# A four-layer graph network on one core: raw rows gathered from the first load on, the last layer without its relation table, PSUM operands and on-chip carries

**Profiler page.** The page is one execution under the profiler, slowest core; times in us unless marked ns, Lnnn a source line. Parts: engine busy times, 40 slices in busy tenths (PEclk is TensorE's granted clock), DMA queues, the critical chain, the costliest instruction groups (busy, mean ns, idle before and its releaser), DMA issues. The chain is left out here.

```text
span 5214.5 us, 29259 instructions
## 1 busy us (share of the span) xinstructions
PE 1381.8 (26%) x5965; PEld 649.7 (12%) x5965; DVE 2573.3 (49%) x6949; ACT 1058.4 (20%) x3112; POOL 3722.9 (71%) x3641
## 2 busy tenths in 40 slices
PE   7000000000000000000577788888847200000000
PEld 3000000000000000000233333333315100000000
DVE  4444433334355555555358777887768222222223
ACT  2000000000000000000257677777744100000000
POOL 0777777776777777776777777777723577777776
PEclk9555555555555555555789898898868655555555
DMA  6222222221122322222135545545433211111111
GB/s 239 73 73 73 72 73 73 73 74 55 48 84 76 84 76 83 76 79 60 52 102 187 197 168 197 192 173 196 170 146 117 73 50 54 50 54 50 54 50 45
DMA packets 186876, 511.78 MB, mean 98 GB/s; under 512 B 69783, under 2 KB 72986, under 8 KB 176824
## 3 DMA queue, kind: packets, MB, share of 16 engines
q1 hardware_dynamic: 68824, 381.39, 19.5%
q0 software_dynamic: 117856, 128.36, 10.8%
HBM read 183.80 MB, written 325.51 MB: 98 GB/s over the span
## 5 line engine op out<-in xcount | busy, mean ns | idle before, releaser
L178 POOL DMA_INDIRECT AR<-xt,Si x1664 | 1746.0, 1049 | 507.2 <-issue 501.4
L454 DVE SCALAR_TENSOR_TENSOR AR<-AR,gf 128x64 f32<-128x64 f32 x1662 | 475.1, 286 | 1486.9 <-DMA AR<-y,I 785.9
L178 POOL DMA_INDIRECT AR<-y,R x832 | 857.2, 1030 | 367.4 <-issue 238.3
L178 POOL DMA_INDIRECT AR<-y,I x832 | 788.4, 948 | 336.2 <-issue 238.6
L996 PE MATMUL ps<-AR,WLR 128*128 128x512 f32 x1248 | 668.4, 664 | 0.0
L1152 DVE SCALAR_TENSOR_TENSOR AR<-AR,gf 128x390 f32<-128x390 f32 x780 | 485.5, 622 | 174.8 <-ACT AR L1138 153.3
L1138 ACT ACTIVATE AR<-AR 128x64 f32<-128x64 f32 x1664 | 501.6, 353 | 0.0
L1003 ACT ACTIVATE AR<-ps 128x512 f32<-128x512 f32 x624 | 374.9, 601 | 131.4 <-PE ps L996 129.1
L352 PE MATMUL ps<-AR 128*98 128x64 bf16 x832 | 80.1, 271 | 1021.0 <-DVE AR L346 1021.0
L797 PE MATMUL ps<-AR,ones 128*128 128x384 f32 (+1 forms) x6 | 3.7, 757 | 1231.0 <-DVE AR L758 1231.0
L650 DVE TENSOR_TENSOR AR<-AR 128x1024 f32<-128x1024 f32 x52 | 64.8, 1246 | 443.5 <-DMA AR<-xt,Si 443.5
(11 more groups left out here) (268 smaller groups left out, 2398.4 us busy)
## 6 DMA issues: line engine op xcount, KB each, us to landing
s<-AR SPq DMA_DIRECT2D x52, 3168.0 KB
s<-AR SPq DMA_DIRECT2D x104, 512.0 KB, 2.7
AR<-xd SPq DMA_DIRECT2D x104, 512.0 KB
s<-AR SPq DMA_DIRECT2D x52, 528.0 KB, 3.2
xd<-AR SPq DMA_DIRECT2D x52, 512.0 KB, 3.7
AR<-xt,Si POOLq DMA_INDIRECT x1664
y<-AR SPq DMA_DIRECT2D x24, 1024.0 KB, 3.9
AR<-y,R POOLq DMA_INDIRECT x832
```

The costliest lines, as they stand in the source:

```text
L178: g.indirect_dma_start(out=o, out_offset=None, in_=table, in_offset=bass.IndirectOffsetOnAxis(ap=idx, axis=0)).then_inc(S[sem], 16)
L454: v.scalar_tensor_tensor(out=buf[:, j, :], in0=buf[:, j - 1, :] if j else prev[:, CH - 1, :], scalar=gf[:, c * CH + j:c * CH + j + 1], in1 ...
```

**Timings so far.**

| | before |
|---|---|
| median of three runs | 5215.3 us (5211.81 to 5219.03) |
| profiled execution, its own time | 5216.39 us |
| its span in the trace | 5214.5 us |
| busy: POOL | 3722.9 us, 71% of the span |
| busy: DVE | 2573.3 us, 49% |
| busy: PE (matmul) | 1381.8 us, 26% |
| busy: ACT | 1058.4 us, 20% |

**Reference program.**

```python
x = layernorm(x + L0(x))   # sum over edges of x[src] @ w[type16]            (16 relations)
x = layernorm(x + L1(x))   # cosine attention, softmax over a node's edges
x = layernorm(x + L2(x))   # 6-head GATv2: leaky_relu(gl[src]+gr[dst]) . att, softmax, mean over heads, bias, selu
x = layernorm(x + L3(x))   # below
msg = coeff[etypes][:, :, None] * feat[src][:, None, :]          # 2 bases, 8 relations
agg = segment_sum(msg, dst)
h = agg.reshape(n, 2 * 64) @ W.reshape(2 * 64, 64) + h_bias + feat @ loop_weight
```

**Modification.**

1. The first `FR = 5` chunks of layer 0 are gathered as raw rows of `x`, from the first load on; DVE, PE and ACT apply the relation weights to them afterwards. Chunks 5 to 51 still come from the table y0. The ring of buffers has 8 places, not 4.
2. Layer 3 has no table: rows of the normalized features (`xt3`) are gathered, each is multiplied by its two basis coefficients (128 columns), the prefix sum runs on 128 columns, and W is applied to the node sums at the end. Loop products are moved beside the gathers.
3. The carries of layers 0 and 3 are applied by a one-hot matmul; their gather, add and scatter are gone.
4. Some DVE operands now lie in PSUM: the histogram's ramps, layer 1's filled rows and weights, layer 2's weights and carry, layer 3's coefficients.
5. The histogram runs two chunks per gathered chunk and the node rows are made before the last chunk; layer 2's maxima are mended beside its last steps; its logits end in another order, with three PSUM banks.
6. The stage between layers 2 and 3 is pipelined differently, and ACT makes half of one product. GpSimd's far branches are taken ahead of the node stages.

The diff, cut to its core:

```diff
+FR = 5
+N0 = 8
+        def raw_chunk_g(e, c, sem):
+            for j in range(CH):
+                gather(ring0(c)[:, j, :], x, Si[:, c * CH + j:c * CH + j + 1], sem)
+        def raw_spread_v(e, c):                      # one row into four masked copies
+            v.tensor_tensor(Z0[:, c % 2, :]..., bc(ring0(c).unsqueeze(2), ...), bc(oa0[...]...), ALU.mult)
+        def raw_turn_t(e, u):                        # u: 4 edge columns, 20 of them
+            for i in range(8):
+                m = t.transpose(PS[2 + i // 4][...], Z0[...], ident[:])
+        def raw_products_t(e, u):
+            for i in range(4):
+                for k in range(2):
+                    m = t.matmul(PS[YB[u % 2][i // 2]][...256 columns...], zT0[...], WAB[:, k, :], start=(k == 0), stop=(k == 1))
+        def raw_pick_v(e, u):
+            for b in range(1, RA):
+                for h, (o, y, m_) in enumerate(raw_out(u, b)):
+                    v.copy_predicated(o, m_, y).then_inc(S["rc"], 1)
...
             v.tensor_tensor(ohh, bc(dhi[:, ch * CH:(ch + 1) * CH].unsqueeze(2), [P, CH, 98]),
-                            bc(hi98.unsqueeze(1), [P, CH, 98]), ALU.is_equal).then_inc(S[f"hoh{min(k, 1)}"], 1)
+                            bc(hip.unsqueeze(1), [P, CH, 98]), ALU.is_equal).then_inc(S[f"hoh{min(k, 1)}"], 1)
...
-        def mend_linear_g(e, L, st):
-            stored_all(e, L, NBUF)
-            gather(fr0, st[:], fixg[:], "rowg")
-            e.wait_ge(S["fr"], 1 * (L + 1))
-            scatter(st[:], fr0, fixs[:], "rows")
+        def carried0_t(e, q):
+            t.matmul(PS[q][:, 0:GN * D], KH[:], TL0[:, q, :], start=True, stop=True).then_inc(S["pmd"], 1)
...
         def px2(e, c):
-            Sv, pe_ = s2v(c), p2v(c)
+            Sv = s2v(c)
+            pe_ = pw2[:, 0:H * CH].rearrange("p (h j) -> p h j", h=H)      # pw2 = PS[5]
...
+        def basis_chunk_g(e, c):
+            for j in range(CH):
+                gather(buf[:, j, :], xt3, Si[:, c * CH + j:c * CH + j + 1], ...)
+        def basis_chunk_v(e, c):
+            ... OH3, PR3, CW3: the 16 edges' two coefficients
+                m3c.then(lambda: v.tensor_tensor(cur[:, k:k + n, :]..., bc(buf[...]...), bc(CW3[...]...), ALU.mult))
+                for j in range(k, k + n):
+                    v.scalar_tensor_tensor(out=cur[:, j, :], in0=cur[:, j - 1, :] ..., in1=cur[:, j, :], ...)   # 128 columns
...
+            e.wait_ge(S["si"], 16)
+            raw_chunk_g(e, 0, "g_0")
             e.wait_ge(S["flag"], 1)
...
+            for c in range(1, FR):
+                raw_chunk_g(e, c, f"g_{c}")
             for i in range(4):
                 e.wait_ge(S[f"ys{i}"], 16 * len(range(i, (NL + 1) // 2, 4)))
-            for c in range(NCH):
-                linear_chunk_g(e, 0, y0, I0, c)
+            for c in range(FR, NCH):
+                linear_chunk_g(e, y0, I0, c)
```

More of the change, by code:

```diff
@@ L17 @@
 R3 = 8
+NBS = 2
 H = 6
@@ L354, in hist_t, with hists, carries_v, carries_t @@
             m.then_inc(S[f"hpe{min(k, 1)}"], 1)
+        def hists(c):
+            return range(2 * (c - FR), min(2 * (c - FR) + 2, NCH))
+        kq, kl = sm[:, 15:16], sm[:, 16:17]
+        ramps = arena(6300, P)
+        upto = arena(6500, P)
+        def carries_v(e, c):
+            c.hold()
+            v.tensor_scalar(ramps, ident[:], pf, None, op0=ALU.mult).then_inc(S["tl"], 1)
+            e.wait_ge(S["pmd"], 1)
+            c.then(lambda: v.tensor_scalar(upto, PS[1][:, 2 * P:3 * P], float(NL), key, op0=ALU.mult, op1=ALU.is_le))
+            c.then(lambda: v.reduce_sum(kq, upto, AX))
+            c.then(lambda: v.tensor_scalar(kq, kq, -1.0, None, op0=ALU.add))
+            c.then(lambda: v.tensor_scalar(KH[:], PS[1][:, 2 * P:3 * P], kq, None, op0=ALU.is_equal))
+            c.up(v.tensor_scalar(kl, kq, -float(NL), key, op0=ALU.mult, op1=ALU.add))
+            c.then(lambda: v.tensor_scalar(LOH[:], lo64[:, 0:NL], kl, None, op0=ALU.is_equal))
+        def carries_t(e):
+            e.wait_ge(S["tl"], 1)
+            t.matmul(PS[1][:, 2 * P:3 * P], ones[:], ramps, start=True, stop=True).then_inc(S["pmd"], 1)
+        def carried_v(e, tl, q, row):
+            v.tensor_tensor(tl[:, q, :].rearrange("p (l d) -> p l d", l=GN),
+                            bc(LOH[:, q * GN:(q + 1) * GN].unsqueeze(2), [P, GN, D]),
+                            bc(row.unsqueeze(1), [P, GN, D]), ALU.mult).then_inc(S["tl"], 1)
         def node_rows_v(e, c, k):
@@ L429, in build, with ring0, linear_chunk_g, linear_chunk_v @@
         GB = arena(13200, NBUF, CH * D)
-        fr0 = arena(19100, D)
         def lin_at(c, j):
             return 16 * c + j
[L435 to L440, removed]
-            for j in range(CH):
[L442 to L448, removed]
+        def ring0(c):
+            b = c % N0
+            return arena(33000 + b * CH * D if b < FR else 13200 + (b - FR) * CH * D, CH, D)
+        def linear_chunk_g(e, tab, idx, c):
+            b = c % N0
+            buf = ring0(c)
+            if c >= N0:
+                e.wait_ge(S[f"s_{b}"], 16 * (c // N0))
+                e.wait_ge(S["lin0"], lin_at(c - N0 + 1, 0))
+            for j in range(CH):
+                gather(buf[:, j, :], tab, idx[:, c * CH + j:c * CH + j + 1],
+                       "late" if c == NCH - 1 and j >= CH // 2 else f"g_{b}")
+        def linear_chunk_v(e, c):
+            buf, prev = ring0(c), ring0(c - 1)
+            if c < FR:
+                e.wait_ge(S["rc"], 24 * (c + 1))
+            else:
+                e.wait_ge(S[f"g_{c % N0}"], 16 * CH * (c // N0 + 1) - (16 * CH // 2 if c == NCH - 1 else 0))
             for j in range(CH):
@@ new lines, in raw_masks_v @@
+        def raw_masks_v(e, c):
+            e.wait_ge(S["pl"], 5)
+            ramp = bc(lo64[:, 0:RA].unsqueeze(1), [P, FR * CH, RA])
+            c.up(v.tensor_scalar(ehi, e16t[:, 0:FR * CH], 2, None, op0=ALU.logical_shift_right))
+            c.then(lambda: v.tensor_scalar(elo, e16t[:, 0:FR * CH], 3, None, op0=ALU.bitwise_and))
+            c.then(lambda: v.tensor_tensor(oa0, bc(ehi.unsqueeze(2), [P, FR * CH, RA]), ramp, ALU.is_equal))
+            c.then(lambda: v.tensor_tensor(mb0, bc(elo.unsqueeze(2), [P, FR * CH, RA]), ramp, ALU.is_equal))
+            c.hold()
@@ new lines, in raw_turn_a @@
+        def raw_turn_a(e, u):
+            e.wait_ge(S["rt"], u + 1)
+            if u >= 2:
+                e.wait_ge(S["ry"], u - 1)
+            for i in range(2):
+                s.copy(zT0[:, u % 2, i * 512:(i + 1) * 512], PS[2 + i][:]).then_inc(S["ra"], 1)
+        def raw_products_t(e, u):
+            e.wait_ge(S["ra"], 2 * u + 2)
+            if u == 0:
+                e.wait_ge(S["y0ea"], NL)
+                e.wait_ge(S["y0ev"], NL)
+            if u >= 2:
+                e.wait_ge(S["rc"], 6 * (u - 1))
+            for i in range(4):
+                for k in range(2):
+                    m = t.matmul(PS[YB[u % 2][i // 2]][:, i % 2 * 256:(i % 2 + 1) * 256],
+                                 zT0[:, u % 2, (2 * i + k) * P:(2 * i + k + 1) * P], WAB[:, k, :],
+                                 start=(k == 0), stop=(k == 1))
+            m.then_inc(S["ry"], 1)
@@ new lines, in raw_out, with raw_first_a @@
+        def raw_out(u, b):
+            c, q = divmod(u, 4)
+            for h in range(2):
+                at = 4 * q + 2 * h
+                yield (ring0(c)[:, at:at + 2, :], PS[YB[u % 2][h]][:].rearrange("p (j b d) -> p j b d", j=2, b=RA)[:, :, b, :],
+                       bc(mb0[:, c * CH + at:c * CH + at + 2, b].unsqueeze(2), [P, 2, D]))
+        def raw_first_a(e, u):
+            e.wait_ge(S["ry"], u + 1)
+            for o, y, m_ in raw_out(u, 0):
+                s.copy(o, y).then_inc(S["rb"], 1)
@@ L702, in layer1_v @@
                 fill1(e, 0, j)
-            for i in range(8):
+            for i in range(9):
                 soft1(e, 0, i)
@@ L755, in mend_soft_v @@
             nb = (heads + 2) // 3
-            e.wait_ge(S[f"t{L}"], NC - 1)
[L757 to L768, removed]
+            if i < heads:
+                v.tensor_scalar(dgm[:, i, :], ident[:], ml[:, i:i + 1], None, op0=ALU.mult).then_inc(S["mv"], 1)
+                return
+            if i == heads:
+                e.wait_ge(S["mv"], (L - 1) * 5 + heads)
+                e.wait_ge(S["mp"], 2 * L - 1)
+            i, (msk, res) = (i - heads, (En, mseg)) if i <= heads + nb else (i - heads - nb - 1, (CTn, mc))
+            if i < nb:
+                k_ = min(3, heads - 3 * i)
+                c.then(lambda: v.tensor_tensor(mk[:, 3 * i:3 * i + k_, :], PS[i][:, 0:k_ * P].rearrange("p (a b) -> p a b", b=P),
+                                               bc(msk[:].unsqueeze(1), [P, k_, P]), ALU.add))
+            elif i == nb:
+                c.then(lambda: v.tensor_reduce(res, mk, AX, ALU.max))
+            else:
+                c.hold()
+                v.tensor_tensor(mseg, ml, mseg, ALU.subtract).then_inc(S["mv"], 1)
+        def mend_soft_v(e, c, L, Tl, heads, base):
```

(175 more changed lines are left out.)

692 lines of the change are left out of this document (381 added, 311 removed), and 6 rows, old and new, of the table names.

**Outcome.** The kernel now needs 7.3% less time.

The changed kernel takes 4835.4 us (median of four runs, 4833.7 to 4837.0) against 5213.9 us for the kernel before in the same session: a ratio of 0.9273, 95% interval 0.9257 to 0.9289, so 7.3% faster. The span of the profiled execution fell from 5214.5 to 4835.0 us, by 379.5.

The account below looks back on a forecast made before the run. The prediction took POOL's string of gathers, one each 1.25 us undisturbed, as the path. Its savings, 130 + 15 + 85 + 20 + 60 - 10 = 300 us, gave 4915 us, from 4820 to 5010.

Parts of the forecast that it names:

- Layer 0: Layer 0's gathers: five chunks beside the table's making leave 752 at about 1.26 us, 948 us; 150 less, net 130 saved.
- the 20: Layer 0: the ring may make POOL wait about one chunk's 16 gathers, 20 us, once.
- The gather's slot of 1.26 us: Layer 0: with the histogram's ramp in PSUM, the 752 remaining gathers take near 1.26 us each, 948 us.
- the sum's 1098: Layer 0 before the change: 832 gathers at 1.32 us each, 1098 us.
- Layer 2: Layer 2's gathers: weights in PSUM save about 1.6 us in each of 52 chunks, 85 us; ACT and PE then close.
- The carries: Ends of layers 0 and 3: carry by gather and scatter falls away, 25 us together; layer 3's new end returns 10.
- Layer 1 and the branches: Layer 1 and the branches: 20 us saved, given without further reasons.
- Between layers 2 and 3: Stage of 232 us, DVE busy for 156: without table products and stores, and with work moved to ACT, 60 us less.
- Layer 3: Layer 3 stays POOL's, 832 x 1.25; its DVE work doubles from a fifth of the time, 10 us lost to collisions.
- The way to a slower kernel: Raw chunks stall the ring over many chunks and DVE bounds layer 3, 26 us a chunk: about 5300 us; slower 0.04.

**Why the prediction was right, and its terms too small.**

Forecast were 4915 us, from 4820 to 5010, and faster with chance 0.94; measured were 4835.4. The direction and the reason were right; the saving was 379.5 us where the sum said 300, because each of its six terms was set too low.

The main cause, shown by runs: POOL's string of indirect gathers is the path, and the change takes gathers off it and stops DVE from stretching the rest. Three parts carry it. With one chunk of raw rows beside the making of layer 0's table in place of five, layer 0's gathers ended 78.1 us later, 19.5 us a chunk, so the five are worth about 98 (an estimate: the fifth was not taken away). With the histogram's ramps in SBUF again, layer 0's gathers took 54.9 us more. With layer 2's two PSUM operands in SBUF again (the weights of its four products of 128x1024, and the carry's product just ahead of them), its gathers took 1201.9 us in place of 1103.7, 98 more and as long as before the change (1203.1). Together that is 251 of the 379.5 us. Of the other 129 one part was run by itself, about 8 us between layers 2 and 3; the rest is read from the two traces, stage by stage.

- **Layer 0** was forecast to save 130: 150, less 20 for a wait of POOL on a full ring. It saved 161.7 up to its last gather (6.4 + 155.3). The step that failed is the 20: POOL waited for the ring three times, for 0.83, 0.93 and 3.28 us, which is 4.1 more than its usual 0.30 each time. The gather's slot of 1.26 us was nearly right (955.1 / 752 = 1.27), the table came 6.4 us earlier besides, and the 832 gathers before had taken 1110.4 us, not the sum's 1098.
- **Layer 2** was forecast to save 85 of its stretched gathers (1.6 us in each of 52 chunks, which is 83), by the weights in PSUM, the rest being lost to ACT and PE. It saved 99.4, but the reason given was about half of it: with the weights alone in SBUF again the gathers lost only 52 of that. The other 46 came back when the carry's product of 0.57 us, which the forecast did not name, read SBUF alone too; in the chunk looked at it delayed the gather ahead of the four products by 0.09 us and so put the following ones where each waits out a product. The split is known to some 15 us only, for layer 2's gathers took 1088 to 1104 us in kernels whose layer 2 is the same. Nor were ACT and PE the limit: POOL's largest wait there was its usual 0.3 us. What is left above 832 undisturbed gathers is about 62 us, nearly all in gathers that begin in the prefix sum's operations of 0.62 us (each gather's length above 0.94, summed by the DVE operation in which it begins).
- **The carries** of layers 0 and 3 were forecast to save 15 net. Layer 0's last gather to its first node gather fell from 19.9 to 7.2 us, and layer 3's end from 92.1 to 83.2: 21.6 together, by the traces alone.
- **Layer 1 and the branches**, forecast 20: 8.5 in the gathers, 7.9 and 6.6 after layers 0 and 1, together 23, by the traces alone.
- **Between layers 2 and 3** the forecast was 60, and 76.5 came. By the traces alone: the wait from layer 2's last gather to the carry's gather fell from 77.2 to 56.0 us, which the forecast left out; one group of nodes takes 15.0 us in the steady rounds where it took 20.8 to 22.0; and from the last node's normalized row to layer 3's first gather 2.2 us pass where the table took 16.1. Only the share of the product moved to ACT was run by itself: with it back on DVE the stage took 8.7 us more, about 8 of them in the rounds.
- **Layer 3** was forecast to lose 10 and lost 2.7. Its DVE work doubled from 233 to 471 us, but that is 45% of the stage, in operations of 0.35 us that hardly stretch a gather, and in one product of 2.25 us that reads one operand from PSUM.
- **The way to a slower kernel**, raw chunks that stall the ring for long and a layer 3 bound by DVE, did not come about: the ring's waits add 4.1 us, and DVE is busy for 45% of layer 3.

The mechanism bears out what the Trainium skill says in "SBUF — State Buffer", section "Who interferes with whom": a DVE instruction with two SBUF inputs contends with a GpSimd instruction that reads SBUF, and the second to start blocks fully. The runs agree where the gather, whose index list lies in SBUF, is the second: beside products with two SBUF inputs it took 1.97 us in place of 0.94 where it waited out a whole one, until 0.82 us after that one product's end, so that with each product cut into halves the same SBUF reads stretched almost no gather (1102.6 us for layer 2's gathers against 1156.1 with whole products). They show no wait the other way: a whole product took 1.21 to 1.26 us in every run.

**What to carry to other kernels.**

Where indirect gathers from GpSimd are the path, look at which DVE operation each stretched one begins in; moving one of that operation's operands to PSUM, or cutting it shorter, takes the wait away without making DVE faster. (The cut was run at one length alone: operations 0.63 us apart beside gathers 1.25 apart.) Price a held-up queue by where its entries begin against the other engine's operations, not by the time they overlap. And let the gathers of a layer begin while its table is being made: raw rows for the first chunks cost other engines work, but the queue that bounds the kernel only a few us of waits.

**What the runs showed of the hardware.**

A gather that begins inside a DVE operation with two SBUF inputs ends about 0.82 us after that operation's end, whatever its length: 0.82 after a comparison of 1.78 us on int32 (the histogram's, with its ramps in SBUF), and 0.82 after a sum of 2.95 us in the changed kernel, which ends at 3640.17:

```profile
3637.22 2.95 DVE L1461 TENSOR_TENSOR AR<-AR 128x2688 f32<-128x2688 f32 x1
3637.70 3.29 POOL L190 DMA_INDIRECT AR<-s,endi  x1 [0.30 <-issue]
```

Over the eight traces, 2987 of the 3002 gathers longer than 1.05 us that began inside a DVE operation end 0.80 to 0.84 us after it. One that begins before the operation, or within its first 0.05 us, is hardly touched: of the 190 that began from 0.15 us before to 0.05 us after the start of a whole product of 128x1024 with SBUF inputs, one waited for its end. SBUF operands alone are not enough: 212 gathers that began inside reductions of SBUF data, 0.18 us or more before their end, took at most 0.95 us. Integer operations of 128x832 with one SBUF input did hold gathers up, to about 1.3 us.

So gathers and products have a phase, and it is worth many microseconds: with the same code in layer 2 its 832 gathers took 1103.7, 1096.2, 1098.9 and 1088.1 us in kernels that differ only elsewhere and did not all run on one chip. The difference lies in the gathers that begin in the prefix sum's operations, which lose 62 us in the first and 46 in the last. What sets the phase at the start of the layer was not run by itself, and the chip is not ruled out. A difference of under 16 us between two versions of this kernel should be read from the stage that was changed.
